# The weight fold of a tokenizer as three fp32r products of split operands

## The diff under test

`wp` and `adj` are split in a high and a low fp32r part. The fold becomes twelve fp32r matmuls per tile in place of four f32 ones. ScalarE makes the high part of the next `wp` slice after it has copied a fold's result; VectorE makes the low part ahead of its turn and subtraction of the last group of a tile. `wp_in` and `wfold_out` have one slot each instead of two, and two early buffers share their place with `y_out`. Lines that begin with ` #` name the engine and are not in the code.

```diff
-            wp_in = sb("wp_in", [P, 2, WINDOWS, D], of=front)
-            wfold_out = sb("wfold_out", [P, 2, 2, D], of=front)
-            adj_fold = sb("adj_fold", [P, WINDOWS, NPAD], of=front)
+            wp_in = sb("wp_in", [P, WINDOWS, D], of=front)
+            wp_split = sb("wp_split", [P, PARTS, WINDOWS, D], F32R, of=front)
+            wfold_out = sb("wfold_out", [P, 2, D], of=front)
+            adj_fold = sb("adj_fold", [P, PARTS, WINDOWS, NPAD], F32R, of=front)
...
+            adj_windows = sb("adj_windows", [P, WINDOWS, NPAD], of=front)
+
+            with ExitStack() as early:
+                adj_rep = sb("adj_rep", [P, 2, NB, NQ, RT], of=early)
+                adj_rows = sb("adj_rows", [P, 2, NB * RT], of=early)
             y_out = sb("y_out", [P, 2, 2, PATCH, P], of=front)
...
 # SyncE, in each tile
                         if with_fold:
-                            sp.wait_ge(fold_done, 2 * (XS * quad + s) + 2)
-                            load_wp(XS * quad + s + 2, s % 2)
+                            sp.wait_ge(wp_low, XS * quad + s + 1)
+                            load_wp(XS * quad + s + 1)
...
 # TensorE
-                def fold(i, s, uses):
-
-                    pe.wait_ge(wp_loaded[s], 32 * uses + 32)
+                def fold(i):
+
+                    pe.wait_ge(wp_low, i + 1)
                     for j, (n0, nn) in enumerate(NODE_SPLIT):
-                        for c in range(WINDOWS):
-                            last = nc.tensor.matmul(ps_y[0:nn, 0, j, :], adj_fold[:, c, n0:n0 + nn],
-                                                    wp_in[:, s, c, :], start=(c == 0), stop=(c == WINDOWS - 1))
+                        terms = [(c, a, v) for c in range(WINDOWS) for a, v in PRODUCTS]
+                        for n, (c, a, v) in enumerate(terms):
+                            last = nc.tensor.matmul(ps_y[0:nn, 0, j, :], adj_fold[:, a, c, n0:n0 + nn],
+                                                    wp_split[:, v, c, :], start=(n == 0), stop=(n == len(terms) - 1))
                         last.then_inc(fold_done, 1)
...
 # ScalarE
+                def wp_high_part(i, first=False):
+                    act.wait_ge(wp_loaded, 32 * i + 32)
+                    if not first:
+
+                        act.wait_ge(fold_done, 2 * i)
+                    nc.scalar.copy(wp_split[:, PART_HIGH], wp_in[:]).then_inc(wp_high, 1)
+
+                def copy_fold(i, first=False):
+                    if not first:
+                        act.wait_ge(fold_stored, 32 * i)
                     for j, (n0, nn) in enumerate(NODE_SPLIT):
                         act.wait_ge(fold_done, 2 * i + j + 1)
-                        nc.scalar.copy(wfold_out[0:nn, s, j], ps_y[0:nn, 0, j, :]).then_inc(fold_copied, 1)
+                        nc.scalar.copy(wfold_out[0:nn, j], ps_y[0:nn, 0, j, :]).then_inc(fold_copied, 1)
...
                         if ahead:
                             x_high_part(t + 1, 1 - u, 2, first=(first and s == 0))
                         if with_fold:
-                            copy_fold(t, u, used)
+                            copy_fold(t, first and s == 0)
+                            if not (fold_last and s == XS - 1):
+                                wp_high_part(t + 1)
...
+                act.wait_ge(adj_windows_ready, 1)
+                nc.scalar.copy(adj_fold[:, PART_HIGH], adj_windows[:]).then_inc(adj_fold_high, 1)
+                wp_high_part(0, first=True)
                 front_quad(0, True, first=True)
...
 # VectorE
+                def wp_low_part(i):
+                    dve.wait_ge(wp_high, i + 1)
+                    nc.vector.tensor_tensor(wp_split[:, PART_LOW], wp_in[:], high(wp_split[:, PART_HIGH]),
+                                            ALU.subtract).then_inc(wp_low, 1)
+
+                def front_quad(quad, first=False, ahead=True, with_fold=False):
                     for s in range(XS):
                         t = XS * quad + s
                         for g in range(NG):
+                            if g == NG - 1 and with_fold:
+                                if first and s == 0:
+                                    dve.wait_ge(adj_fold_high, 1)
+                                    nc.vector.tensor_tensor(adj_fold[:, PART_LOW], adj_windows[:],
+                                                            high(adj_fold[:, PART_HIGH]), ALU.subtract
+                                                            ).then_inc(adj_fold_ready, 1)
+                                wp_low_part(t)
                             if g < NG - 1:
                                 x_turn(t, quad, s, g + 1, first=(first and s == 0))
                             elif s < XS - 1:
                                 x_turn(t + 1, quad, s + 1, 0)
                             elif ahead:
                                 x_turn(t + 1, quad + 1, 0, 0)
                             if first and s == 0:
                                 adj_low_part(g)
                             x_low_part(t, s % 2, g)
```

More of the change, by code:

```diff
@@ L116, in tokenizer_block @@
             adj_last = sb("adj_last", [P, NPAD], of=front)
-            adj_rep = sb("adj_rep", [P, 2, NB, NQ, RT], of=front)
-            adj_rows = sb("adj_rows", [P, 2, NB * RT], of=front)
             row_mask = sb("row_mask", [P, 2], of=front)
+            adj_windows = sb("adj_windows", [P, WINDOWS, NPAD], of=front)
+            with ExitStack() as early:
+                adj_rep = sb("adj_rep", [P, 2, NB, NQ, RT], of=early)
+                adj_rows = sb("adj_rows", [P, 2, NB * RT], of=early)
             y_out = sb("y_out", [P, 2, 2, PATCH, P], of=front)
@@ L139, in tokenizer_block @@
         fold_adj_loaded = sem("fold_adj_loaded")
+        adj_windows_ready = sem("adj_windows_ready")
+        adj_fold_high = sem("adj_fold_high")
         adj_fold_ready = sem("adj_fold_ready")
@@ L156, in tokenizer_block @@
         y_stored = [[sem(f"y_stored{s}{j}") for j in range(2)] for s in range(2)]
-        wp_loaded = [sem(f"wp_loaded{s}") for s in range(2)]
+        wp_loaded = sem("wp_loaded")
+        wp_high = sem("wp_high")
+        wp_low = sem("wp_low")
         fold_done = sem("fold_done")
         fold_copied = sem("fold_copied")
-        fold_stored = [sem(f"fold_stored{s}") for s in range(2)]
+        fold_stored = sem("fold_stored")
         wfold_loaded = [sem(f"wfold_loaded{s}") for s in range(len(LOADS))]
@@ L191, in load_x, with load_wp @@
                     sp.dma_start(x_in[:, s, 0:ROW], x_rows[bass.ds(t * P, P), :]).then_inc(x_loaded[s], 16)
-                def load_wp(f, s):
+                def load_wp(f):
                     for c, m0 in enumerate(M_START):
-                        sp.dma_start(wp_in[:, s, c], wp_rows[m0:m0 + P, bass.ds(f, 1), :].squeeze(1)
-                                     ).then_inc(wp_loaded[s], 16)
+                        sp.dma_start(wp_in[:, c], wp_rows[m0:m0 + P, bass.ds(f, 1), :].squeeze(1)
+                                     ).then_inc(wp_loaded, 16)
                 def load_y(b, n):
@@ L223, in _ @@
                 for c, m0 in enumerate(M_START):
-                    sp.dma_start(adj_fold[:, c, 0:NODES], adj[m0:m0 + P, :]).then_inc(fold_adj_loaded, 16)
-                load_wp(0, 0)
+                    sp.dma_start(adj_windows[:, c, 0:NODES], adj[m0:m0 + P, :]).then_inc(fold_adj_loaded, 16)
+                load_wp(0)
                 load_x(1, 1)
-                load_wp(1, 1)
                 load_x(2, 2)
@@ L235, in _ @@
                     load_x(t + XS, s)
-                    if s < 2:
-                        sp.wait_ge(fold_done, 2 * t + 2)
-                        load_wp(t + 2, s)
+                    if t + 1 < PATCH:
+                        sp.wait_ge(wp_low, t + 1)
+                        load_wp(t + 1)
                 with sp.Fori(FOLD_QUADS, QUADS_X - 1) as quad:
                     front_quad(quad, False)
-                for s in range(2):
-                    sp.wait_ge(fold_stored[s], 16 * PATCH)
+                sp.wait_ge(fold_stored, 32 * PATCH)
                 sp.wait_ge(x_turned, NG * (XTILES - 2))
@@ L273, in store_y, with store_fold @@
                     pool.dma_start(y_dram[t, n0:n0 + nn], y_out[0:nn, u, j]).then_inc(y_stored[u][j], 16)
-                def store_fold(i, s):
+                def store_fold(i):
                     for j, (n0, nn) in enumerate(NODE_SPLIT):
                         pool.wait_ge(fold_copied, 2 * i + j + 1)
-                        pool.dma_start(wfold_rows[n0:n0 + nn, bass.ds(i, 1), :].squeeze(1), wfold_out[0:nn, s, j]
-                                       ).then_inc(fold_stored[s], 16)
+                        pool.dma_start(wfold_rows[n0:n0 + nn, bass.ds(i, 1), :].squeeze(1), wfold_out[0:nn, j]
+                                       ).then_inc(fold_stored, 16)
                 make_identity(nc, pool, ident, ident_ready)
@@ L298, in front_quad @@
                         if with_fold:
```

(35 more changed lines are left out.)

## The program it belongs to

```python
xg = x.reshape(b, p, s2, f).transpose(0, 1, 3, 2)          # b=256, p=16, s2=16, f=207
h = gelu(einsum('nm,bpmd->bpnd', adj, xg) @ w1)            # adj (207, 207), w1 (16, 64)
g = einsum('nm,bpnd->bpmd', adj, h) @ w2                   # w2 (64, 16)
out = g.reshape(b, p, f * s2) @ wp                         # wp (3312, 512)
# ... layer norm, attention, layer norm, experts follow
```

## Baseline

| | before |
|---|---|
| median of three executions | 2336.33 us (2334.57 to 2338.11) |
| profiled execution | 2333.83 us, span 2332.2 us |
| TensorE matmul busy over the span | 2182.9 us (94%) |
| VectorE, ScalarE busy over the span | 1119.6 us (48%), 1251.2 us (54%) |
| first and last matmul of the fold begin at | 31.3 us, 230.6 us |
| TensorE busy from 137 to 164 us (fold tiles) | 27.00 of 27.00 us |
| VectorE, ScalarE busy from 137 to 164 us | 17.37 us, 16.56 us |
| TensorE busy from 297 to 338 us (tiles without fold) | 41.00 of 41.00 us |
| DMA share of these two stretches | 0.92, 1.00 |

### Profiler output for the unedited kernel

The page is one execution under the profiler, slowest core; times in us unless marked ns, Lnnn a source line. Parts: engine busy times, 40 slices in busy tenths (PEclk is TensorE's granted clock), DMA queues, the critical chain, the costliest instruction groups (busy, mean ns, idle before and its releaser), DMA issues. The chain is left out here.

```text
span 2332.2 us, 40664 instructions
## 1 busy us (share of the span) xinstructions
PE 2182.9 (94%) x15856; PEld 1451.7 (62%) x15856; DVE 1119.6 (48%) x1755; ACT 1251.2 (54%) x1752; POOL 279.9 (12%) x279
## 2 busy tenths in 40 slices
PE   7999999999999999999999994999998667999998
PEld 4666786555555555555555553666665426888886
DVE  6666885422232222222222223777776644555553
ACT  4666778766666666666666652222222125666664
POOL 1111110000000000000000002010000003444432
PEclk9999999999999999999999996999999888999999
DMA  8999999121222212221212105000000126676764
GB/s 319 334 331 348 335 353 329 60 65 50 59 68 67 67 49 67 67 67 58 67 59 68 46 10 186 19 19 18 18 18 37 73 103 200 180 202 176 195 181 78
DMA packets 182569, 294.29 MB, mean 126 GB/s; under 512 B 9189, under 2 KB 116312, under 8 KB 171736
## 3 DMA queue, kind: packets, MB, share of 16 engines
q1 hardware_dynamic: 155352, 189.74, 24.8%
q0 software_dynamic: 27136, 103.41, 13.8%
HBM read 189.83 MB, written 103.28 MB: 126 GB/s over the span
## 5 line engine op out<-in xcount | busy, mean ns | idle before, releaser
L525 ACT ACTIVATE hidden<-ps_hid 128x1024 f32<-128x1024 f32 x416 | 403.7, 1022 | 354.1 <-PE ps_hid L387 354.1
L690 DVE TENSOR_TENSOR g_sb<-ps_g,g_sb 128x512 fp32r<-128x512 f32 x208 | 143.9, 692 | 684.8 <-ACT g_sb L533 684.8
L411 PE MATMUL ps_h<-wfold_b,g_sb 128*128 128x512 f32 x1536 | 387.6, 401 | 0.0
L411 PEld LDWEIGHTS ps_h<-wfold_b,g_sb 128*128 128x128 f32 x1536 | 278.4, 188 | 162.1 <-issue 106.5
L339 PE MATMUL ps_y<-xs,adjT 32*128 32x512 f32 (+1 forms) x5120 | 305.3, 394 | 8.6 <-DVE xs L611 8.6
L339 PEld LDWEIGHTS ps_y<-xs,adjT 32*128 32x128 f32 (+1 forms) x5120 | 238.6, 165 | 80.1 <-issue 19.2
L411 PE MATMUL ps_h<-wfold_a,g_sb 128*128 128x512 f32 x960 | 242.4, 401 | 0.0
L411 PEld LDWEIGHTS ps_h<-wfold_a,g_sb 128*128 128x128 f32 x960 | 173.9, 188 | 102.6 <-issue 67.8
L397 PE MATMUL ps_g<-hidden,w2pair 128*32 128x512 f32 x1664 | 222.4, 607 | 1.3 <-ACT y_out L475 1.3
L387 PE MATMUL ps_hid<-y_split,w1t 32*128 32x512 f32 x2496 | 201.7, 426 | 1.3 <-ACT hidden L525 1.3
L1640 PE MATMUL ps_hid<-pickedT,w_sb 128*128 128x512 f32 x768 | 192.3, 400 | 1.6 <-DVE pickedT L1749 1.6
(11 more groups left out here) (154 smaller groups left out, 2386.8 us busy)
## 6 DMA issues: line engine op xcount, KB each, us to landing
x_in<-in_x SPq DMA_DIRECT2D x32, 1656.0 KB, 11.2
y_dram<-y_out POOLq DMA_DIRECT2D x32, 1024.0 KB, 6.5
w_in<-in_L_ffn_w SPq DMA_DIRECT2D x32, 1024.0 KB, 6.3
y_dram<-y_out POOLq DMA_DIRECT2D x32, 640.0 KB, 8.0
y_turned<-y_dram SPq DMA_DIRECT2D x32, 640.0 KB, 5.5
y_turned<-y_dram SPq DMA_DIRECT2D x64, 256.0 KB, 2.9
y_turned<-y_dram SPq DMA_DIRECT2D x32, 512.0 KB, 4.6
wp_in<-in_L_tok_wp SPq DMA_DIRECT2D x32, 256.0 KB, 3.6
```

Source lines behind the costliest of these rows:

```text
L411: last = nc.tensor.matmul(ps_h[:, s, :], g_sb[:, u, a, cols], wfold_at(v, 2 * n + c), start=(n == 0 and c == 0 and m == 0), stop=(n == STE ...
L525: nc.scalar.activation(hidden[:, i % 2, 2 * half:2 * half + 2, :], ps_hid[:, 2 * half:2 * half + 2, :], ACT.Gelu).then_inc(gelu_done, 1)
L690: nc.vector.tensor_tensor(g_sb[:, i % 2, PART_LOW, :], ps_g[:, i % 2, :], high(g_sb[:, i % 2, PART_HIGH, :]), ALU.subtract).then_inc(g_low, 1)
```

## Expected

The prediction took TensorE alone to bound the fold tiles. Its terms, +20 us of waiting, -12 us from the faster fold and +2.5 us at the start, gave about +10 us: 2346 us, most likely between 2333 and 2358.

## Timing with the edit

Run time stayed within half a per cent, up by 0.44%.

The changed kernel takes 2344.41 us (median of 7 executions, 2342.64 to 2351.6) against 2335.3 us for the kernel before in the same comparison (2331.96 to 2338.11): 9.1 us more, a ratio of 1.0044 with a 95% interval of 1.0031 to 1.0057. (The ratios in this document are not those of the two medians and can differ from them in the last digits.) The profiled execution has a span of 2342.3 us against 2332.2 us, 10.1 us more.

What follows compares the result with a forecast made beforehand.

Steps and rivals of the forecast that it cites:

- What bounds the kernel there: In the fold tiles, TensorE alone was to be the bound at 13.1 us a tile, with slack on ScalarE and VectorE.
- The gain: In the fold, twelve fp32r matmuls were to take 3.0 us or less: 0.7 to 0.9 us less per tile, about 12 us.
- The price: Chain after each fold, about 6.05 us to the next tile's subtraction: TensorE waits some 1.3 us in 15 tiles, 20 us lost.
- The loads: In the fold tiles, the loads of wp seemed to land in time; no cost was given.
- The start: In the first tile, the splits of adj and wp were to add some 2 to 3 us to a start bounded by VectorE.
- The sum: Whole kernel: +20 - 12 + 2.5, about +10 us, so 2346 us; chance of slower 0.67.

## Afterwards

### Why the prediction was right

The main cause of the longer time is a wait of TensorE that the new instruction order on VectorE makes: the subtraction that gives TensorE the last group of the next tile can only run after the previous fold is over. That lengthened each of 15 tiles by 1.15 us, 17 us in all, against 11 us that the faster fold gave back over 16 tiles; a start that was 3.3 us later makes up the rest. With the low part of wp moved behind that subtraction, in the tiles behind the first, and nothing else, the kernel took 2326.47 us in place of 2344.41 us and the tile with a fold 12.43 us in place of 13.55 us (13.08 us before the change). With the first tile put in that order too it took 2324.09 us, by the medians 10 us less than the 2334.15 us of the kernel before: then nearly all of the 11 us is kept.

- **What bounds the kernel there.** The forecast was that TensorE alone sets the 13.1 us of a fold tile, and that ScalarE and VectorE have slack. That held. With the same added work on both, the kernel with the low part moved had TensorE busy in 27.00 of 27.00 us while VectorE was busy for 19.27 and ScalarE for 19.60 us.
- **The gain.** Twelve fp32r matmuls were to take 3.0 us or somewhat less in place of 3.65 us, 0.7 to 0.9 us less a tile and about 12 us in all. They take 2.95 us in place of 3.63 us: 0.68 us a tile, 11 us over 16 tiles. The kernel with all of the change's cost but an f32 fold took 2355.52 us, 11.1 us more than the changed one, which is this gain measured by itself (the traces have 10.5 us of it between the start of the first fold and the end of the last). The Trainium skill, "FP8 and Floating Point Precision", section "TensorE Precision Notes", says that true FP32 takes four passes through the array; by that, and if each of the twelve fp32r matmuls takes one pass, which the page does not say, four f32 matmuls are 16 passes against 12, an estimate of 0.75 for the ratio. The measured ratio of the fold is 2.95/3.63 = 0.81, so the direction agrees and the gain is smaller.
- **The price.** The chain of copy, high part, low part, turn and subtraction was to end 6.05 us after the fold, and TensorE to wait 1.3 us in each of 15 tiles, 20 us in all. The chain ends 132.44 + 5.70 = 138.14 us, 0.35 us sooner than forecast, because on ScalarE and VectorE an instruction begins about 0.1 us before the record of the one ahead of it ends (ScalarE's high part at 133.03 us, its copy until 133.13). TensorE goes on 5.75 us after the fold. The tile without its fold grew from 9.45 to 10.60 us, 1.15 us a tile, 17 us in all: the mechanism as forecast, the size a sixth too large. The Trainium skill, "PSUM — Partial Sum Buffer", section "Engine vs sequencer instructions", says that the queues of ScalarE and VectorE are strict FIFO. The trace agrees: VectorE sat idle for 4.42 us ahead of the low part of wp, and the subtraction, which needed nothing of the fold, came only behind it.
- **The loads.** The forecast took it that the loads of wp into the single slot land in time. They do: ScalarE's high part of wp begins at 133.03 us right behind its copy of the fold, without idle time, and a load lands 5.4 us after its issue in a tile of 13.55 us.
- **The start.** 2 to 3 us were put down to the splits in the first tile. The first fold begins 3.27 us later than before the change. The 80 fills ahead of it begin 3.52 us later, and 2.48 us of that went when the splits of the first tile were moved too. The other 1.04 us stood there, nearly all of it, when the first fills began (18.00 us against 17.08), and the forecast had no term for it. The fills themselves ran 0.25 us faster than before (6.22 against 6.47 us).
- **The sum.** +20 - 12 + 2.5 was about +10 us. The measured terms, 17 - 11 + 3.3, make 9.3 us, the medians differ by 9.1 us, the spans by 10.1 us. The price was 3 us too large, the gain 1 us too large and the start 0.8 us too small. The mechanism was foreseen; that these errors left only about 1 us in the sum is in part luck.

What stays open: why the very first fills begin about 1 us later in all four traces of the changed kernel and its variants (17.87 to 18.07 us) than in the one trace of the kernel before (17.08 us). The first copy out of the loaded adj runs at 8.18 us against 7.04 us, when the load lands. No instruction ahead of it was changed, but the buffer that the load fills has another place; neither this nor chance was tested.

### What to carry to other kernels

Before adding an instruction to an engine that runs in program order, ask what stands behind it and how far ahead of its use that work had run; here a 1.23 us subtraction with 4.4 us of waiting in front of it took away the whole lead of VectorE over TensorE. VectorE and ScalarE, busy for two thirds of the time, had room for more work, but not at every place in its order. Put what hangs on the bottleneck's latest result behind the work that feeds its next step: the same twelve matmuls made the kernel 0.4% slower in one place and 0.35% faster in the other.

### What the runs showed of the hardware

The first tile showed a cost on top of the wait. The granted clock of TensorE in each stretch is the last figure but two. The changed kernel, after 5.35 us without a matmul:

```profile
28.00:30.00 2.00, 1.63 (x16) 1.37 (x20) 2.00 (x3) 0.50 (x1) 0.00 (x0) 0.50 0.13 47
30.00:32.00 2.00, 2.00 (x32) 1.53 (x28) 2.00 (x3) 0.70 (x2) 0.00 (x0) 0.69 0.03 12
```

The kernel with all low parts moved, after 2.69 us without one:

```profile
25.00:28.00 3.00, 2.11 (x36) 1.84 (x40) 3.00 (x4) 0.00 (x0) 0.00 (x0) 1.00 0.59 244
```

The kernel before, after 2.25 us without one:

```profile
25.00:28.00 3.00, 3.00 (x32) 2.43 (x36) 3.00 (x3) 1.04 (x1) 0.00 (x0) 0.50 0.86 363
```

At a granted clock of 0.50 (1.2 GHz) and then 0.69 in the mean of two microseconds the 80 fills took 6.22 us, at 1.00 (2.4 GHz) 4.92 us. The length of the idle time alone does not tell it: the kernel before had 0.50 from 25 to 28 us after only 2.25 us of idle time, and 6.47 us for the same fills. Nor is it the same each time for the same instructions: the two variants that leave the order in the first tile as it is, the one with only the later tiles reordered and the one with an f32 fold, had 0.50 for longer and took 7.62 and 7.28 us for these fills, after 4.11 and 4.44 us of idle time. So two traces can differ by more than a microsecond here without any change in the program. The waits of about a microsecond in the later tiles left the granted clock at 1.00 (137 to 164 us of the changed kernel).
